# First feed-forward matrix as three float32r products of high and low parts

### Which function is being tuned?

```python
hidden = jnp.einsum('bsd,df->bsf', x, W1) + b1          # W1: 256 x 1024
imag = w_imag * jnp.sin(theta + hidden * 0.1)
quantum_phase = jnp.cos(theta) * w_real + jnp.sin(theta) * w_imag
q = hidden + quantum_phase * imag * 0.1
act = jax.nn.relu(q)
return jnp.einsum('bsf,fd->bsd', act, W2) + b2
...
x = _layernorm(x + _L1_ffn_ref(x, ...), axis=-1)
```

### What was edited?

The first matrix is kept in two float32r parts, high and low, made once at the start by VectorE from a raw copy. Where the input is transposed, ScalarE writes the high part and VectorE subtracts it from the bank for the low part (four subtractions of 512 columns in a sequence). A unit's two float32 products become six float32r products.

```diff
-            "x3": 4, "fw": 16, ...
+            "x3": 4, "x3_low": 4, "fw": 16, ...
...
-        w_f1 = sb("w_f1", [P, KD, NF * P])
+        w_f1 = sb("w_f1_high", [P, KD, NF * P], F32R)
+        w_f1_low = sb("w_f1_low", [P, KD, NF * P], F32R)
...
-        x1T, x3T = r_a, r_a
+        x1T = r_a
+        x3T = nc.alloc_sbuf_tensor_at("x3_high", [P, KD, T + 1], F32R, offset=nc.sbuf_base - 4 * KD * (T + 1))
...
+        x3T_low = nc.alloc_sbuf_tensor_at("x3_low_part", [P, KD, T], F32R, offset=r_b_at)
...
+            if k == "x3":
+                return "x3_low", 2 * key[1] + key[2] + 1
...
-            load(w_f1[:], A["W1"].rearrange("(k p) n -> p k n", p=P))
+            load(w_raw1, A["W1"].rearrange("(k p) n -> p k n", p=P))
...
             then(v.tensor_copy(w_in[:], w_raw))
             then(v.tensor_tensor(w_in_low[:], w_raw, w_in[:].bitcast(F32), ALU.subtract))
+            then(v.tensor_copy(w_f1[:], w_raw1))
+            then(v.tensor_tensor(w_f1_low[:], w_raw1, w_f1[:].bitcast(F32), ALU.subtract))
             dve.wait_ge(c_pool, 12)
...
+                    elif k == "x3":
+                        _, h, kd = key
+                        (src,) = full(dve, b, key)
+                        dve.wait_ge(S["x3"], at(b, "x3", 2 * h + kd + 1))
+                        v.tensor_tensor(x3T_low[:, kd, h * HALF:(h + 1) * HALF], src,
+                                        x3T[:, kd, 1 + h * HALF:1 + (h + 1) * HALF].bitcast(F32), ALU.subtract).then_inc(S["x3_low"], 1)
...
-                                pe.wait_ge(S["x3"], at(b, "x3", 2 * h + 2))
+                                pe.wait_ge(S["x3_low"], at(b, "x3_low", 2 * h + 2))
...
-                        last = mm(bank[plan[whole][0][0]], w_f1[:, kd, f * P:(f + 1) * P],
-                                  x3T[:, kd, 1 + h * HALF:1 + (h + 1) * HALF], start=(kd == 0), stop=(kd == KD - 1))
+                        fs, hs = slice(f * P, (f + 1) * P), slice(h * HALF, (h + 1) * HALF)
+                        x_high, x_low = x3T[:, kd, 1 + h * HALF:1 + (h + 1) * HALF], x3T_low[:, kd, hs]
+                        dst = bank[plan[whole][0][0]]
+                        mm(dst, w_f1[:, kd, fs], x_high, start=(kd == 0), stop=False)
+                        mm(dst, w_f1_low[:, kd, fs], x_high, start=False, stop=False)
+                        last = mm(dst, w_f1[:, kd, fs], x_low, start=False, stop=(kd == KD - 1))
```

More of the change, by code:

```diff
@@ L330, in program @@
             **{f"m{i}": 16 * 4 * len(range(i, NU, SLOTS)) for i in range(SLOTS)},
-            "x3": 4, "fw": 16, "fn": 16, "fr": 16, "sin": 16, "fz": 16, "act": 16, "b2": 2, "out": 32,
+            "x3": 4, "x3_low": 4, "fw": 16, "fn": 16, "fr": 16, "sin": 16, "fz": 16, "act": 16, "b2": 2, "out": 32,
         }
@@ L338, in program @@
         c_dve = ctx.enter_context(nc.semaphore("c_dve"))
-        LATE = {n: (0, per[n]) for n in ("x3", "fw", "fn", "fr", "sin", "fz", "act", "b2", "out")}
+        LATE = {n: (0, per[n]) for n in ("x3", "x3_low", "fw", "fn", "fr", "sin", "fz", "act", "b2", "out")}
         LATE.update({n: (16, 8) for n in ("ln_stat", "ln_eps", "ln_rstd", "ln_done")})
@@ L405, in program @@
         w_raw = r1[:, 0:4096].rearrange("p (j k n) -> p j k n", j=4, k=KD)
+        w_raw1 = r1[:, 4096:4096 + KD * NF * P].rearrange("p (k n) -> p k n", k=KD)
         probs = r1[:, :].rearrange("p (s n) -> p s n", s=8)
@@ L468, in given_back @@
                 return "x0_low", 2 * key[1] + key[2] + 1
-            if k in ("x1", "x2", "x3", "at"):
+            if k == "x3":
+                return "x3_low", 2 * key[1] + key[2] + 1
+            if k in ("x1", "x2", "at"):
                 return k, 2 * key[1] + key[2] + 1
@@ L533, in program @@
         N_LOADS = 27
-        N_C_ACT, N_C_DVE = 18, 27
+        N_C_ACT, N_C_DVE = 18, 29
         back, ahead1, left = r4[:, 0:P], r4[:, P:2 * P], r4[:, 2 * P:2 * P + 1]
```

### What did one profiled run look like?

How to read it: one execution, slowest core, us unless ns; L and a number is a source line. 1 busy time by engine, 2 the same in 40 slices (tenths; PEclk the granted TensorE clock), 3 DMA queues, 4 the chain that set the end, 5 groups by cost and what they waited for, 6 DMA issues and landing times.

```text
span 7534.0 us, 118500 instructions
## 1 busy us (share of the span) xinstructions
PE 6499.3 (86%) x35072; PEld 3558.1 (47%) x35072; DVE 4841.8 (64%) x9707; ACT 3671.8 (49%) x4871; POOL 1217.1 (16%) x1824
## 2 busy tenths in 40 slices
PE   7698888988889888898888988889888998888988
PEld 5255363543635436364353634536345363453633
DVE  5656658566575665756667566675656756567575
ACT  3353735536354363544635446354453644536345
POOL 2012021120201202012030120302102021020212
PEclk9799999999999999999999999999999999999989
DMA  1302111021110201103011030110302103011020
GB/s 42 53 7 39 25 37 27 7 44 22 36 24 7 50 16 36 24 7 54 12 36 24 7 54 12 36 24 7 59 8 36 25 9 57 8 36 27 18 45 7
DMA packets 153101, 208.10 MB, mean 28 GB/s; under 512 B 31216, under 2 KB 75248, under 8 KB 152432
## 3 DMA queue, kind: packets, MB, share of 16 engines
q1 hardware_dynamic: 152432, 199.78, 14.8%
HBM read 136.76 MB, written 58.72 MB: 26 GB/s over the span
## 4 chain that ended last, share of the span: by engine, by line
PE 42%; issue 33%; POOL 9%; DVE 8%; ACT 2%; DVEq 1%; POOLq 0%; ACTq 0%
PE banks L1146 13%; PE bank L1349 10%; PE bank L1317 6%; DVE neg L1065 5%; PE banks L1337 4%; POOL r L714 4%; PE bank L1146 3%; PE bank L1255 2%; POOL ln_s L698 2%; PE banks L1157 1%; ACT r L834 1%; PE bank L1253 1%; POOL xf L708 1%; POOL xs L703 1%; POOL ln_s L696 1%
## 5 line engine op out<-in xcount | busy, mean ns | idle before, releaser
L834 ACT ACTIVATE r<-banks 128x1024 f32<-128x1024 f32 x2048 | 2007.2, 1024 | 691.0 <-PE banks L1337 688.2
L1065 DVE TENSOR_REDUCE neg<-bank 128x1 f32<-128x512 f32 x2560 | 1647.2, 686 | 541.2 <-PE bank L1317 522.5
L1349 PE MATMUL bank<-r,v_aug 128*32 128x512 f32 x8192 | 1125.7, 624 | 11.1 <-ACT r L834 10.2
L1057 DVE TENSOR_REDUCE neg<-bank 128x1 f32<-128x1024 f32 x768 | 917.1, 1223 | 153.4 <-PE bank L1317 143.3
L1368 PE MATMUL banks<-r_a,w_f 128*128 128x512 f32 x1024 | 565.0, 660 | 332.9 <-DVE r L1112 332.5
L696 POOL TENSOR_TENSOR ln_s<-ln_s,cols 128x1 f32<-128x1 f32 x512 | 131.4, 257 | 3951.8 <-DVE ln_s L934 3951.8
L1381 PE MATMUL banks<-w_f,r 128*128 128x256 f32 x2048 | 586.7, 414 | 24.9 <-ACT r L751 14.3
L854 ACT ACTIVATE r<-banks,cols 128x512 f32<-128x512 f32 x256 | 172.7, 681 | 617.7 <-DMA k_scratch<-k_parts 322.4
L714 POOL TENSOR_TENSOR r<-r 128x512 f32<-128x512 f32 x256 | 326.4, 1275 | 901.2 <-DVE r L1103 901.2
L1381 PEld LDWEIGHTS banks<-w_f,r 128*128 128x128 f32 x2048 | 362.9, 196 | 177.2 <-issue 107.5
L1368 PEld LDWEIGHTS banks<-r_a,w_f 128*128 128x128 f32 x1024 | 177.3, 200 | 525.3 <-DVE r L1112 366.4
(11 more groups left out here) (167 smaller groups left out, 11265.3 us busy)
## 6 DMA issues: line engine op xcount, KB each, us to landing
q_scratch<-q_parts SPq DMA_DIRECT2D x64, 512.0 KB, 9.7
q_first<-q_scratch SPq DMA_DIRECT2D x192, 128.0 KB, 4.9
q_second<-q_scratch SPq DMA_DIRECT2D x192, 128.0 KB, 6.1
q_own<-q_scratch SPq DMA_DIRECT2D x192, 128.0 KB, 12.0
q_late<-q_scratch SPq DMA_DIRECT2D x192, 128.0 KB, 6.6
xs<-x SPq DMA_DIRECT2D x64, 256.0 KB, 2.7
out<-xf SPq DMA_DIRECT2D x32, 512.0 KB, 3.2
k_stack<-k_scratch SPq DMA_DIRECT2D x96, 128.0 KB, 4.1
```

Of the source, the lines that this page charges most:

```text
L834: a(probs[:, 4 * (c % 2) + h, :], ps03[:, lo:lo + 2, :].rearrange("p a n -> p (a n)"), ACT.Exp, scale=1.0 / HD ** 0.5).then_inc(S["p"], 1)
L1057: last = v.tensor_reduce(neg[:, u % 2, n:n + 1], ps47[:, lo:lo + 2, :].rearrange("p a n -> p (a n)"), AX.X, ALU.max, negate=True).then_inc ...
L1065: v.tensor_reduce(neg2[:, n, r:r + 1], src, AX.X, ALU.max, negate=True).then_inc(S["mx"], 1)
L1349: last = mm(bank[7][32 * h:32 * h + 32, :], v_aug[:, TT * r + c, u % KV, :], probs[:, 4 * (c % 2) + h, r * HALF:(r + 1) * HALF], start=(c ...
```

### What were the times without the change?

| what | before |
|---|---|
| time, median of 3 (lowest to highest) | 7524.81 us (7524.66 to 7537.35) |
| profiled execution, its time / its span | 7535.86 / 7534.0 us |
| TensorE matmul busy | 6499.3 us (86%), 35072 instructions |
| VectorE busy | 4841.8 us (64%) |
| ScalarE busy | 3671.8 us (49%) |
| GpSimd busy | 1217.1 us (16%) |
| mean granted TensorE clock | 0.947 of full speed |
| TensorE idle before the first matrix's products, until VectorE's line 1112 | 332.5 us |

### What was expected?

It took VectorE, or a transfer, as the limit where most of TensorE's saving falls. From 7525 us it took 32 us for the path and added 3 us for the start: 7496 us, range 7450 to 7532 us.

### Did it help?

The edit cost 0.53% of the run time.

The kernel after takes 7574.88 us (median of 5 runs, 7542.12 to 7580.97) against 7524.81 us before (median of 5, 7519.51 to 7537.35): a ratio of 1.0053, 95% interval 1.0028 to 1.0077. It is slower by half a per cent. The medians lie 50 us apart, the two profiled executions 39 us.

A forecast was written before the change was run, and what follows sets the result against it.

The forecast's parts named there:

- VectorE limits the stretch with the maxima: Second feed-forward, where score maxima are mixed in, 3470 to 3485 us: VectorE busy 15.00 of 15.00 us, TensorE 14.16.
- the 80 us saved on TensorE: Feed-forward units: six float32r products save 0.3 us in each of 256, most where VectorE or a transfer limits.
- 2 us a sequence on the path, 32 us in all: Feed-forward: two places on the path shorten, together 2 us a sequence, 32 us over 16 sequences.
- 0.5 us up to the first maxima: After the idle gap, six records take 4.45 us; with half the columns the first maxima come perhaps 0.5 us sooner.
- 1.5 us in VectorE's later waits: Second half of the feed-forward: about five waits of VectorE for TensorE shrink by 0.3 us each, 1.5 us a sequence.
- The start costs 3.4 us: Ahead of the first transpose: VectorE's split of 2,048 new columns adds 3.4 us, all on the path.
- The four subtractions in a sequence cost nothing: Early feed-forward: the four new subtractions of 512 columns fit into TensorE's idle gap of 18.98 us.
- The clock stays as it is: Whole kernel: the sum 7525 - 32 + 3 holds no term for a change of TensorE's clock.
- one more fall to half clock in each sequence: Rival, where VectorE limits: idling TensorE loses some 2 us a sequence, 7555 us; slower by over 0.2% had chance 0.17.
- The sum: Whole kernel: 7525 - 32 + 3 = 7496 us.

### Why was the prediction wrong?

The prediction was a gain of 29 us, to 7496 us; the kernel became 50 us slower, 7574.9 us. The main cause is TensorE's granted clock. (A turn of the loop is taken here from a sequence's first feed-forward product to that of the next one; the gap is the 19 us in which TensorE stands idle, early in the feed-forward, until a transfer has landed.) The change makes the products of the first matrix shorter; in the second half of the feed-forward TensorE then waits longer for VectorE, and in 10 of 13 complete turns of the kernel after more than 12 us of the feed-forward behind the gap ran at half clock (1.2 GHz), against 2 of 13 before. With a fourth, otherwise needless product added to each three in the units of the second half, the kernel took 7514.6 us against 7574.9 us without it; put into the first half instead, the same number of products gave 7565.4 us; and with two thirds of the first matrix's products taken away it took 7662.1 us.

- *VectorE limits the stretch with the maxima, so most of the 80 us saved on TensorE is not gained.* Right: in that stretch VectorE is busy 14.67 of 15 us after and TensorE 13.20 instead of 14.16, and where the clock held, a feed-forward took 113.6 us against 115.8, not the 5 us less that 80 us over 16 sequences would be.
- *2 us a sequence on the path, 32 us in all: 0.5 us up to the first maxima, 1.5 us in VectorE's later waits.* Too high even where the clock held: 1.4 us behind the gap. (The other 0.8 us of the 2.2 between 115.8 and 113.6 us are no gain, as the first product only starts that much later.) Up to the first maxima's product it was 0.6 us in the mean (4.65 to 4.03 us), so the later waits gave about 0.8 us. And it was counted for all 16 sequences, though the clock fell in most.
- *The start costs 3.4 us.* The split itself takes 3.5 us, the first transpose came 2.5 us later. With the whole splitting but the float32 products of before the kernel took 7531.4 us against 7526.0 us: 5 us more, with an interval of 4 us less to 11 us more, which holds the 3.4. The four subtractions in a sequence cost nothing, as said, though not all of them lie in the gap: the first product waits 0.78 us for one, and the gap behind it takes that up. A turn of the kernel with the splitting alone took 464.7 us against 465.1 before.
- *The clock stays as it is; one more fall to half clock in each sequence, at some 2 us, would give 7555 us, as the way to the other side.* This is the step that failed. The sum put the clock at nothing. The mechanism was named as a rival and is what happened, but it was ranked too low and mis-sized: the 2 us had no row behind them. Measured, the clock stayed at half for up to 17 us, with TensorE full, and such a feed-forward took 119.9 us against 113.6, 6.3 us more. The rest of the turn behind it is longer too: 351.2 us with 27.3 us of it at half clock in that sequence, against 349.4 with 23.9 where the feed-forward's clock held.
- *The sum.* In means over 13 turns, with the later first product taken out: the feed-forward behind the gap is 1.4 us longer where 2 us were to be gained (8.3 us more of it at half clock), and the rest of the turn, put at nothing, loses 1.9 us (4.7 us more at half clock). Together a turn is 3.3 us longer, 43 us in the 13 turns; what lies ahead of them and behind gives some 4 us back, and 39 us is the difference between the two profiled executions.

The prediction took a clock of 1.00, read in 15 us in which VectorE is the limit, as given. The two stretches right behind it, in the same feed-forward of the kernel before, held a warning that was not priced: TensorE waits more there, and its clock is 0.86 and 0.91. In the mean it was already at half clock for 8.8 us of each feed-forward behind the gap. Table of stretches, kernel before (PE, PEld, DVE, ACT, POOL, then clock, DMA share, GB/s):

```profile
3485.00:3500.00 15.00, 12.02 (x34) 5.88 (x34) 10.49 (x17) 4.24 (x7) 3.24 (x4) 0.86 0.01 3
3500.00:3515.00 15.00, 13.01 (x40) 5.78 (x39) 12.16 (x18) 4.09 (x6) 3.49 (x5) 0.91 0.00 0
```

The Trainium skill, "TensorE: Matmul & The Clock Gate", section "A second HAM failure mode: psum-queue depth-cycling", tells of a kernel that cycles through PSUM banks and whose TensorE idles briefly between groups of products often enough for its clock to swing between half and full. This case agrees: the units take turns in four banks, the wait just ahead of the fall shown was 1.79 us, and the clock had two levels only; what part the banks have in it, no run here isolates. The Trainium skill, "FP8 and Floating Point Precision", section "TensorE Precision Notes", says that a true float32 product makes four passes through the array. The pace agrees: a float32 product has two records 0.43 us apart, 0.86 us, and a float32r product of the same size takes 0.23 us.

Two things stay open. A wait of 1.79 us did not always bring a fall: in the sequence of the kernel after that begins at 3445.7 us the waits at the same place, 1.79 and 1.69 us, passed at full clock. What else decides, the position in time or what TensorE did before, no run isolates. And the 1.9 us that the rest of the turn loses are read from the traces, not tested. In every kernel with float32r products for the first matrix this part has more half clock than before, and its time goes with it. With the later first product taken out it was 347.3 us with 21.0 at half clock before, 347.1 with 21.3 with the splitting alone, 348.2 with 24.2 with the fourth product in the second half, 349.2 with 25.7 in the kernel after, and 349.7 with 27.3 with two thirds of the products taken away: some 0.4 us for each microsecond at half clock. Within the kernel before alone the turns show as much, 5.0 us between those with 17.1 and those with 30.7 us at half clock. Why this part has more half clock even where the feed-forward holds its clock, nothing here shows.

### What carries over to other kernels?

Where another engine limits a stretch, TensorE's work there is not free to shrink: less of it gained little here (1.4 us a sequence where the clock held), and it can cost the clock, which is then missing where TensorE is the limit. Before shortening products in such a stretch, look at the granted clock of that stretch and its neighbours, and give a fall a chance and a price of its own. The trace of before gives no upper bound for it: its longest half-clock stretch inside a feed-forward, apart from the one that begins in the gap, was 6.8 us, and after the change it was 17.1. When a kernel is slower with less work, put needless products in at one place at a time and read the clock with each. Here the place that won the time back, the second half of the feed-forward, was the one where the clock fell.

### What did the runs show of the hardware that was not expected?

- More work made the kernel faster: 512 products added to the kernel after, 8 a unit instead of 6, gave 7534.1 us against 7574.9, and 64 added products in two units of sixteen gave 7531.1 us. Less work made it slower: 7662.1 us with 1,024 products less.
- A half-clock stretch went on for 17 us while TensorE was busy 15.91 of 17.00 us in the rows.
- The same program's time follows the mean granted clock from run to run: 7504.8 us at 0.948 to 7543.2 us at 0.941 for the kernel with the fourth product in two units.
- Where TensorE goes between score products and the float32r products of a unit's half, starts are 0.32 to 0.34 us apart instead of 0.23 us: in the rows below (timeline of TensorE, kernel after) the first of the three products and the second, and the third and the next score product. So a half of three products takes 0.90 us from its first start to that of the next score product, not the 0.70 us of three starts. For a float32 half the same distance was 1.06 us (kernel before, 3459.81 to 3460.87 us).

```profile
3505.29 0.50 PE L1385 MATMUL banks<-x_high,w_f_high 128*128 128x512 f32 x1 [1.79 <-DVE r L1126]
3505.63 0.40 PE L1386 MATMUL banks<-x_high,w_f_low 128*128 128x512 f32 x1
3505.87 0.39 PE L1387 MATMUL banks<-x_low_part,w_f_high 128*128 128x512 f32 x1
3506.19 0.50 PE L1331 MATMUL bank<-k_stack,q_second 48*128 48x512 f32 x2
```
